# Local attention: where the mask is added to the scores

### What is the reference?

```python
# after a first attention over chunk summaries, DEPTH = 2 layers of
# windowed attention (8 heads of 64, WINDOW = 512) and a gated feed-forward
def local_attention(q, k, v):
    ...
    sim = jnp.einsum('bhwid,bhwjd->bhwij', bq, bk)
    i = bt[:, :, None]
    j = btk[:, None, :]
    mask = (i < j) | (i > j + WINDOW) | (j == -1)
    sim = jnp.where(mask, -jnp.finfo(sim.dtype).max, sim)
    attn = jax.nn.softmax(sim, axis=-1)
    out = jnp.einsum('bhwij,bhwjd->bhwid', attn, bv)
    return out.reshape(b, h, n, d)

def _layer(x, wqkv, qs, ksc, wo, lg, lb, w1, b1, w2, b2):
    ...
    x = x + o @ wo
    ...                      # shift, layer norm
    h = h @ w1 + b1
    a, g = jnp.split(h, 2, axis=-1)
    h = a * jax.nn.gelu(g, approximate=False)
    x = x + h @ w2 + b2
```

### Which lines change?

The products of the mask with the identity leave TensorE's program. VectorE adds the mask to the scores in PSUM, in place, before it takes the maximum, and drains its pipeline between the two. With 640 keys and mask number 4 the addition covers two blocks of 128 columns; for the other masks it covers all columns.

```diff
-def mask_pieces(tile):
-
-    if tile.mask == 4:
-        return [(0, 128), (512, 128)]
-    n = 128 * tile.nk
-    return [(p, min(512, n - p)) for p in range(0, n, 512)]
...
-                    for p, kc, w in key_pieces(X):
+                    pieces = key_pieces(X)
+                    for p, kc, w in pieces:
                         kc += RING * (h // 2)
-                        t.matmul(ps[0:X.m, p:p + w], qb[ro:ro + 64, q0:q0 + X.m], kr[ro:ro + 64, kc:kc + w],
-                                 start=(p % 512 == 0), stop=False, tile_position=(ro, 0))
-                    for p, w in mask_pieces(X):
-                        mm = t.matmul(ps[0:X.m, p:p + w], ident[0:X.m, 0:X.m], mask_of(X, p, w),
-                                      start=False, stop=True)
+                        mm = t.matmul(ps[0:X.m, p:p + w], qb[ro:ro + 64, q0:q0 + X.m], kr[ro:ro + 64, kc:kc + w],
+                                      start=(p % 512 == 0), stop=(p + w in (512, 128 * X.nk)), tile_position=(ro, 0))
                     mm.then_inc(full_a[s.a % 2], 1)
...
                     v.wait_ge(full_a[s.a % 2], a + 1)
+                    if X.mask == 4:
+                        ends = ps.rearrange("p (j q) -> p j q", q=128)[:, 0:5:4, :]
+                        v.tensor_tensor(out=ends, in0=ends,
+                                        in1=maskt[:, 2560:2816].rearrange("p (j q) -> p j q", q=128), op=OP.add)
+                    else:
+                        v.tensor_tensor(out=ps[0:m, 0:w], in0=ps[0:m, 0:w], in1=mask_of(X, w), op=OP.add)
+                    v.drain()
                     v.tensor_reduce(out=ng[0:m, n % 4:n % 4 + 1], in_=ps[0:m, 0:w], axis=AX, op=OP.max,
                                     negate=True).then_inc(s_mx, 1)
```

More of the change, by code:

```diff
@@ L752, in build_program, with mask_of @@
         N_C0, N_C1 = 2, 17
-        def mask_of(tile, p, w):
+        def mask_of(tile, w):
             if tile.mask == 5:
-                return minit[0:4, p:p + w]
-            lo = 640 * tile.mask + (tile.mc + p if tile.mask < 4 else p // 4)
+                return minit[0:4, 0:w]
+            lo = 640 * tile.mask + tile.mc
             return maskt[:, lo:lo + w]
```

### Where does the old version spend its time?

The page is one execution under the profiler, slowest core; times in us unless marked ns, Lnnn a source line. Parts: engine busy times, 40 slices in busy tenths (PEclk is TensorE's granted clock), DMA queues, the critical chain, the costliest instruction groups (busy, mean ns, idle before and its releaser), DMA issues.

```text
span 2472.4 us, 44063 instructions; the slowest of 8 cores (2448.6 to 2472.4 us)
## 1 busy us (share of the span) xinstructions
PE 2089.7 (85%) x13865; PEld 1096.6 (44%) x14024; DVE 1283.5 (52%) x2328; ACT 905.4 (37%) x1906; POOL 384.8 (16%) x444
## 2 busy tenths in 40 slices
PE   2248995357899999989999798899998999989987
PEld 1123442123444555545455453354454554545444
DVE  4357995335545555464554534554546555464631
ACT  2232454124334354353543432433424344342420
POOL 0012331000012011020201200203213031121203
PEclk9569997665999999999999998999999999999999
DMA  6866556666277485745637763264262442625333
GB/s 162 190 163 129 129 136 127 86 142 120 86 185 145 156 171 128 208 116 172 153 108 192 126 186 103 94 224 149 85 213 90 142 164 84 218 73 181 110 124 116
DMA packets 122805, 351.46 MB, mean 142 GB/s; under 512 B 20186, under 2 KB 40282, under 8 KB 120472
## 3 DMA queue, kind: packets, MB, share of 16 engines
q1 hardware_dynamic: 100728, 239.47, 30.8%
q0 software_dynamic: 21856, 109.16, 22.1%
HBM read 342.20 MB, written 86.86 MB: 174 GB/s over the span
## 4 chain that ended last, share of the span: by engine, by line
PE 64%; DVE 12%; DMA 7%; issue 6%; DVEq 5%; ACT 4%; SPq 1%; ACTq 0%; POOL 0%; another core or an unknown queue 0%; POOLq 0%
PE pg L1260 28%; PE pg L1273 10%; PE pa L1137 5%; PE pa L1183 3%; DMA wqkvb<-xs 3%; PE pt L1195 3%; PE pa L1228 3%; PE pa L1171 3%; DMA xTb<-xT_sp 2%; PE pa L1186 2%; DVEq L1455 2%; DVE ng L1605 2%; DVE bst L1453 2%; DVE xin L1644 1%; DVEq L1513 1%
## 5 line engine op out<-in xcount | busy, mean ns | idle before, releaser
L1260 PE MATMUL pg<-hT,w1r 128*128 128x384 bf16 (+1 forms) x4224 | 708.4, 326 | 0.4
L1260 PEld LDWEIGHTS pg<-hT,w1r 128*128 128x128 bf16 x4224 | 407.9, 98 | 282.9 <-issue 18.5
L1273 PE MATMUL pg<-w2s,ms 128*128 128x512 bf16 (+1 forms) x1568 | 433.2, 383 | 12.8 <-DVE ms L1686 7.6
L1686 DVE SCALAR_TENSOR_TENSOR ms<-pg,b1b,gl 128x384 bf16<-128x384 f32 (+1 forms) x264 | 163.2, 618 | 417.6 <-PE pg L1260 417.6
L1391 ACT ACTIVATE pr<-pa,ng 128x640 bf16<-128x640 f32 (+4 forms) x304 | 229.4, 754 | 409.1 <-DVE ng L1605 374.0
L1421 ACT ACTIVATE gl<-pg,b1b 128x384 bf16<-128x384 f32 (+1 forms) x264 | 153.3, 581 | 477.5 <-PE pg L1260 477.4
L1605 DVE TENSOR_REDUCE ng<-pa 128x1 f32<-128x640 f32 (+4 forms) x304 | 234.8, 772 | 178.8 <-PE pa L1186 175.5
L1195 PE MATMUL pt<-identb,pr 128*128 128x128 bf16 (+1 forms) x1408 | 132.5, 224 | 65.5 <-DVE pT L1614 31.4
L992 POOL TENSOR_TENSOR rs<-rs,b2b 128x512 f32<-128x512 f32 (+1 forms) x76 | 96.6, 1273 | 533.5 <-DMA rs<-mid_sp 532.5
L1273 PEld LDWEIGHTS pg<-w2s,ms 128*128 128x128 bf16 (+1 forms) x1672 | 132.1, 97 | 80.5 <-issue 13.4
L1195 PEld LDWEIGHTS pt<-identb,pr 128*128 128x128 bf16 (+1 forms) x1408 | 96.7, 100 | 143.3 <-issue 113.4
(11 more groups left out here) (157 smaller groups left out, 2428.3 us busy)
## 6 DMA issues: line engine op xcount, KB each, us to landing
w1r<-w1b_sp SPq DMA_DIRECT2D x264, 512.0 KB, 4.4
w1b_sp<-w POOLq DMA_DIRECT2D x14, 1536.0 KB, 17.4
mid_sp<-xin POOLq DMA_DIRECT2D x72, 256.0 KB, 2.7
rs<-mid_sp SPq DMA_DIRECT2D x72, 256.0 KB
wqkvb<-xs SPq DMA_DIRECT2D x32, 512.0 KB, 7.1
x2r<-xs SPq DMA_DIRECT2D x22, 512.0 KB, 6.2
xTb<-xT_sp SPq DMA_DIRECT2D x26, 384.0 KB, 6.7
xf_sp<-x2r POOLq DMA_DIRECT2D x18, 512.0 KB, 6.8
```

The source lines that it names most:

```text
L1260: mm = t.matmul(pg[:, 512 * q:512 * q + w], w1r[n % RW1][:, 1024 * q + 128 * c:1024 * q + 128 * c + 128], hT[:, 388 * c + c0:388 * c + c0 ...
L1273: mm = t.matmul(pg[0:X.m, 512 * hf:512 * hf + 512], ms[:, 388 * j + q0:388 * j + q0 + X.m], w2s[:, DIM * j + 512 * hf:DIM * j + 512 * hf + ...
L1686: v.scalar_tensor_tensor(out=ms[:, c0:c0 + w], in0=pg[:, 512:512 + w], scalar=b1[l][:, NJ + i:NJ + i + 1], in1=gl[n % 2][:, 0:w], op0=OP.a ...
```

### How fast was the old version?

| what | before |
|---|---|
| time, median of 3 executions (lowest to highest) | 2473.22 us (2472.7 to 2479.0) |
| the profiled execution's own time | 2473.96 us |
| its span on the slowest core; all cores | 2472.4 us; 2448.6 to 2472.4 us |
| TensorE busy, share of the span | 85% |
| VectorE busy | 52% |
| ScalarE busy | 37% |
| GpSimd busy | 16% |
| mean granted TensorE clock, share of full speed | 0.932 |
| share of the mask products (L1186) in the chain that ended last | 2% |
| share of the maximum (L1605) in it | 2% |

### What was expected?

TensorE was taken to set the pace of most units, busy 18.35 of 20 us. About 85 us off it, some 60 given back in waits for VectorE, net 25 us: 2450 us predicted, range 2400 to 2505.

### What happened to the run time?

The kernel now needs 1.2% more time.

The changed kernel takes 2505.66 us (median of five executions, 2497.41 to 2507.16) against 2474.33 us for the kernel before (median of five, 2472.7 to 2479.0): ratio 1.012, 95% interval 1.010 to 1.0139. It is slower by about 31 us, just above the forecast range. Executions in which the cores of one die ran at a visibly lower granted clock are left out of all medians here; with its one such execution the kernel before has 2474.56 us.

What follows compares the result with a forecast made beforehand.

Steps and rivals of the forecast that it cites:

- the price of the mask products: On TensorE, 0.34 us from mask products to next product, over 304 units: removing them frees 80 to 100 us.
- about 85 us off TensorE: TensorE time counted as removed with the mask products, before some 60 us given back in new waits for VectorE.
- The second support of the forecast: On TensorE, all mask products are busy for 91.8 us, read beside the 80 to 100 us to be removed.
- What the addition itself takes: On VectorE, about 0.4 us per 256-column addition plus 0.1 for the drain, about 160 us more in all.
- What it would make of VectorE: In the attention stages VectorE goes from 12.95 to about 17 of 20 us, above 90% if TensorE shrinks fully.
- What is given back: Some 60 of the 85 us off TensorE return as new waits for VectorE, leaving net 25 us.
- the way from scores to exponential: Scores to maximum grow from 0.29 plus 0.77 to about 1.3 us, some 0.2 us a unit where it binds.
- The other side: VectorE becomes pace-setter, `pt` copies late, 0.1 us more a unit, lower clock: near 2510 us; chance of slower 0.33.

### Why was the prediction wrong?

The main cause of the outcome: the addition on VectorE costs 63 us, and the mask products on TensorE that it replaces cost only 32 us, each within some 5 us. Four kernels show both: with neither form of the mask 2443.04 us, with the products alone 2474.33, with the addition alone 2505.66, with both 2539.26.

**The step that failed: the price of the mask products.** The forecast read 0.34 us from the start of the mask products to the next product on TensorE and made 80 to 100 us of TensorE time out of it, "about 85 us off TensorE". Taking them away was worth 32 us. The 0.34 us was misread. The stretch that it came from shows, on the timeline of the kernel before, four weight loads (PEld) for the feed-forward products behind the mask, but three products (PE):

```profile
1753.78 0.29 PE L1186 MATMUL pa<-maskt,identb 128*128 128x128 bf16 x2
1754.12 0.81 PE L1273 MATMUL pg<-w2s,ms 128*128 128x512 bf16 x3
```
```profile
1753.85 0.58 PEld L1273 LDWEIGHTS pg<-w2s,ms 128*128 128x128 bf16 x4
```

One product's record is missing from the trace; 0.216 us, the spacing of such products, of the 0.34 us belong to it. The page of the kernel before shows the same in total, 1568 products for 1672 weight loads:

```profile
L1273 PE MATMUL pg<-w2s,ms 128*128 128x512 bf16 (+1 forms) x1568 | 433.2, 383 | 12.8 <-DVE ms L1686 7.6
L1273 PEld LDWEIGHTS pg<-w2s,ms 128*128 128x128 bf16 (+1 forms) x1672 | 132.1, 97 | 80.5 <-issue 13.4
```

Where all records are there, the distance is short:

```profile
1735.99 0.11 PEld L1186 LDWEIGHTS pa<-maskt,identb 128*128 128x128 bf16 x2 [0.26 <-issue]
1736.00 0.28 PE L1186 MATMUL pa<-maskt,identb 128*128 128x128 bf16 x2
1736.06 0.58 PEld L1273 LDWEIGHTS pg<-w2s,ms 128*128 128x128 bf16 x4
1736.12 1.03 PE L1273 MATMUL pg<-w2s,ms 128*128 128x512 bf16 x4
```

From 1736.00 to 1736.12: 0.12 us for both products of a unit. 224 of the 304 units have two products of this form; in 168 of them the trace shows 0.12 us, and in 48 the 0.34 us. With both forms of the mask, where no product's record is missing, 212 of the 224 show 0.12 us. By such distances (0.06 us for 128 columns to 0.23 for 512) all mask products together, the wider ones of the other units included, come to an estimated 43 us of TensorE's time at the full clock, of which some 32 came through to the end. The Trainium skill, "VectorE: DVE Perf Modes", section "The TRN2 errata", gives a matmul as 6 cycles more than its columns at 2.4 GHz; an estimate from it is 2 x 134 cycles, 0.11 us, and the trace agrees with 0.12.

The second support of the forecast, the busy time of all mask products (91.8 us), misled in the same direction. The durations of matmuls overlap their neighbours: these two are shown as 0.28 us long and occupy 0.12. Between the kernel with both forms and the changed one, whose traces lack no product's record, TensorE's busy time differs by 49 us (2116.9 against 2068.1), and not by 92.

**What the addition itself takes was right.** 0.4 us for 256 columns was forecast and 0.43 measured; 0.1 for the drain, measured 0.07 from the end of the addition to the start of the maximum; about 160 us in all, measured 147 us in additions and some 22 in drains. What it would make of VectorE was too high: 17 us busy in 20 were forecast from 12.95 before; but 24 units of 0.5 us in a stage of 84 us add less than 3 us in 20. Measured were 61 of 88 us, 13.8 in 20, against 52 of 84, 12.3 in 20, before.

**What is given back: right in size, partly by luck.** The forecast took 60 us for new waits for VectorE; the addition costs 63 us. But the 60 was set as two thirds to three quarters of the overrated 85 us, with a VectorE that would be over 90% busy, and it was never that. The forecast saw the way from scores to exponential grow by only 0.2 us a unit, because it set the removed products against the addition; as these were short, that way grew by nearly 0.4 us (0.5 inserted, 0.12 removed; from the first score product to the maximum the traces show 0.77 us before and 1.15 after, medians). It counted on VectorE's queue for the rest. The runs show the two halves apart: as much VectorE work put behind the maximum, where no exponential waits for it in its own unit, costs 32 us over the kernel with neither form; the scores' signal given 0.43 us later in 261 of 304 units, with no work added anywhere, costs 27 us. The split is rough, as a later signal also holds VectorE's queue (74 us more of standing in front of the maximum). And most of the new waits do not stand where the forecast looked: of the 50 us that four kinds of TensorE waits grew by, 27 are waits for ScalarE's copies out of `pt`. In the case followed on the chain of waits, the exponential in front of such a copy in ScalarE's order was late. With either half alone these waits stood at 35.5 us, against 32.8 with neither form and 53.6 in the changed kernel; so neither half alone makes this growth, and why the two together do stays open.

**The other side.** Slower, near 2510 us, was forecast with a chance of 0.33, by way of VectorE as the pace-setter, late copies out of `pt`, 0.1 us more a unit and a falling clock. The time and the 0.1 us came (31 us over 304 units), and so did late copies, though mostly those of ScalarE. VectorE did not become the pace-setter: it is busy for 61 of 88 us in a stage. The granted clock of the slowest core fell only from 0.932 to 0.929, that of all eight from 0.933 to 0.928; stages that kept 1.00 grew by 2.6 and 3.0 us, those at 0.98 by 4.0 and 4.2, and at most 10 of the 31 us can be the clock's.

### What carries over to other kernels?

Price a small product on TensorE by the distance between starts, over many cases, and count weight loads against products first, since a missing record looks like cost. Before moving work off the busiest engine, set what it really gives up against what the receiver's extra time costs: here 0.12 us of TensorE a unit were bought with 0.5 us on a hand-over chain, of which about 0.2 us a unit came through to the end, though VectorE had a third of its time free. In this fixed order over three engines roughly half of the loss came with the work alone and half with the delay alone, so that placing the work off the chain would save only part of it.

### What did the runs show of the hardware?

- A VectorE addition with both inputs in SBUF (256 columns) took 0.42 to 0.43 us in the 252 cases in which no elementwise operation of GpSimd on SBUF tiles overlapped it, and 0.59 to 2.65 us in the 52 in which one did. The addition of the change (scores in PSUM, mask in SBUF) stayed at 0.42 to 0.43 us in all 224 cases, and a maximum with one SBUF input at 0.45 in all 304, 55 of them beside GpSimd. The Trainium skill, "GPSIMD Engine Reference", section "Specifications", calls the SBUF interfaces shared with VectorE, with contention for instructions that have two SBUF inputs; this trace agrees, with 2.59 us in the case shown, and the longest case adds 2.2 us.
- A 1024-column normalisation from SBUF to SBUF (`hn`) shows the same in the kernels before and after: 1.2 to 2.5 us in the 9 cases beside GpSimd work, where 0.79 to 0.81 us is its time in the 29 others. Before the change:

```profile
1728.45 2.52 DVE L1668 TENSOR_SCALAR hn<-xin,sta 128x1024 bf16<-128x1024 f32 x1 [0.38 <-ACT sta L1295]
```

- The trace of the kernel before lacks the records of 104 of 1672 feed-forward products, and those of the changed kernel and of the one with both forms lack none; so the busy times of TensorE in such traces can't be compared as they stand.
